# Attention with ones beside the values, turned blocks for its normalisation, and a new order of the first stage

## The chip, the cores and the metric

The kernel runs on the eight cores of one Trainium2 chip. Each core has two of the sixteen batches and works alone; nothing is exchanged. The metric is the device time of the slowest core in microseconds. A core has five engines that run their own instruction lists and wait for each other by semaphores: TensorE (PE), VectorE (DVE), ScalarE (ACT), GpSimd (POOL) and SyncE (SP), which here issues the loads.

## The reference, cut

One decoder layer for x of (16, 128, 256) and a context of the same shape: causal self-attention with LayerNorm, residual and LayerNorm; cross-attention on an RMS-normed x with a mask on keys and a sigmoid gate, residual and LayerNorm; then a mixture of 8 experts, 2 of them taken, with a shared expert, residual and LayerNorm.

```python
Xn = layernorm(x) * ln_g + ln_b
Q, K, V = Xn @ Wq + bq, Xn @ Wk + bk, Xn @ Wv + bv        # 16 heads of 16
A = softmax(where(causal, Q @ K.T / 4, -inf))
r = x + (A @ V) @ Wo + bo;  x1 = layernorm(r)
xr = rmsnorm(x1);  A = softmax(where(mask, (xr @ wq.T) @ (ctx @ wk.T).T / 4, -inf))
x2 = layernorm(x1 + sigmoid(xr @ wg.T) * ((A @ (ctx @ wv.T)) @ wo.T))
w = top-2 softmax of x2 @ gate_w.T
y = x2 + sum_e w_e * (gelu(x2 @ wd_e.T + bd_e) @ wu_e.T + bu_e) + shared(x2)
out = layernorm(y)
```

## The kernel before

Every tile has 128 tokens (or 128 rows of keys) on its partitions. The two batches of a core, b = 0 and 1, go through the same stages in turn: attention a (self) of 0, attention a of 1, attention b (cross) of 0, attention b of 1, then the experts of 0 and of 1. Each engine's list is written by hand at the end of its block, for instance L385 to L417 for ScalarE, L613 to L654 for VectorE; a number behind a name is the batch, so `attended(0, 1)` is attention a of batch 1.

The scores of all 16 heads of one batch fill four of the eight PSUM banks, the tensor `S`, with 32 rows of q and k for a group of heads. The other four banks are `GA` and `GB`, one of each for a batch. So only one attention can be in `S` at a time. For each of the four attentions:

- `causal_a` or `masked_b` writes a mask into `S` (start of the accumulation), and `high_products` (L717) adds rough scores from the upper halves of q and k, with queries as rows. `maxima` (L474) reduces `S` over the keys to a negated maximum per query and head: 2048 elements a partition on VectorE.
- `turn_maxima` and `scores` (L753) turn the maxima and write the exact scores, with keys as rows, with the maxima added through `head_row`. For attention a, head groups 2 and 3 get the mask `later` first.
- `weights` (L341) takes the exponentials on ScalarE, into `e`. For attention a, groups 0 and 1 are masked afterwards by GpSimd, `drop_later_keys` (L249).
- `attend` (L777): eight fp32 matmuls of 32 columns of ones give the sums of the weights, each repeated for its 16 rows (`GA`), and sixteen give the products with the values (`GB`). Heads come in pairs, padded with 16 zero columns.
- `attended` (L479): reciprocal of 256 sums, then a multiplication, gives `o_t`.

After attention a, `residual_a` (PE, L801) puts x plus bias into `GA` by an identity matmul, `out_a` adds the projection, and VectorE computes two variances (`mv_r`, `mv_a`), GpSimd two inverse roots, VectorE the two normalised tensors `xr` and `x1`. `turn_xr`, `normed_b`, `query_b` and `queries_b` make q of attention b. A similar identity matmul (`residual_c`) starts the sum of the experts.

Ahead of all this PE runs twelve matmuls on a constant tile (`keep_clock`, L682). SyncE issues the loads in the order of L192 to L208; the two masks are the eighth and ninth, and `row_bc` (three bias rows sent to all partitions) the eleventh:

```python
load(mask_u8[:, :, :].rearrange("p b k -> p (b k)"), mask_rows_in.to_broadcast([P, NB * P]), mask_ld)
load(maskc_u8[:, :], mask_cols_in, mask_ld)
load(wo_a[:, :, :], wo_a_in, woa_ld)
load(row_bc[:, :, :].rearrange("p a n -> p (a n)"), rows_in.to_broadcast([P, 3 * D]), rows_ld)
```

GpSimd's list waits for `row_bc` in `value_bias(0)`, which stands ahead of `drop_later_keys(0)`.

## Time and profile before

| what | value |
|---|---|
| median of 3 runs | 72.02 us (71.68 to 72.24) |
| the profiled execution: its time, and the span of its slowest core | 72.19 us, 69.9 us (core 3) |
| spans of the eight cores | 68.2 to 69.9 us |
| PE busy (share of the span) | 56.6 us (81%) |
| VectorE | 43.0 us (61%) |
| ScalarE | 21.8 us (31%) |
| GpSimd | 14.8 us (21%) |

The span runs from the first to the last instruction of a core; the time of the execution includes some 2.3 us around it. Busy shares are means over the span. In the rows below GB or GA is one of the PSUM banks, a form such as 128x16 bf16<-128x2048 f32 is output and input, and an fp32 matmul is recorded twice, once for each pass.

### The profile page before, as it was taken

Reading aid. Unit: us, or ns where it says so; the run is one execution under the profiler, and the core shown is the slowest. Engines: PE = TensorE matmul, PEld = TensorE weight load, DVE = VectorE, ACT = ScalarE, POOL = GpSimd, SP = SyncE. Lnnn points to the kernel's source line nnn. Section 1 sums busy time; section 2 is a strip of 40 time slices with the busy share of each in tenths; the row PEclk is TensorE's granted clock in tenths of the full one; section 3 lists DMA queues with packets and bytes.
Section 4 is the critical chain, followed back from the end, with each engine's and each line's share of the span. In section 5 each row is a group of like instructions: output and inputs, shape, how many; then the busy total and the mean of one; then the engine's idle time right before and its main releaser. Section 6 shows DMA issues by size and latency. Waiting matters only on the chain.

```text
span 69.9 us, 1612 instructions; the slowest of 8 cores (68.2 to 69.9 us)
## 1 busy us (share of the span) xinstructions
PE 56.6 (81%) x646; PEld 42.2 (60%) x646; DVE 43.0 (61%) x110; ACT 21.8 (31%) x46; POOL 14.8 (21%) x38
## 2 busy tenths in 40 slices
PE   3996999999279998696985994963999999999600
PEld 1342989786058756574853764642798779988300
DVE  4635449706609985379968499955488773534530
ACT  2802242357310223800037400059703620190000
POOL 5932000000794007600034000034000060003030
PEclk9999999999999999999999999999999999999996
DMA  0958950049994000000000000000000000000102
GB/s 0 244 85 214 328 186 14 1 158 407 410 395 167 23 0 5 0 0 0 0 0 9 0 0 0 0 9 0 0 0 0 0 0 0 0 9 0 68 7 75
DMA packets 2822, 4.92 MB, mean 70 GB/s; under 512 B 768, under 2 KB 1408, under 8 KB 2816
## 3 DMA queue, kind: packets, MB, share of 16 engines
q1 hardware_dynamic: 2672, 4.83, 21.7%
q8 instruction: 5, 0.08, 0.5%
q10 hardware_dynamic: 144, 0.01, 0.2%
q14 instruction: 1, 0.01, 0.0%
HBM read 4.57 MB, written 0.26 MB: 69 GB/s over the span
## 4 chain that ended last, share of the span: by engine, by line
PE 37%; DVE 19%; DMA 17%; SPq 7%; POOL 6%; issue 5%; ACT 4%; POOLq 1%; DVEq 1%
DMA row_bc<-in_rows 17%; SPq L190 7%; DVE nm L476 6%; PE GA L782 6%; PE GA L895 5%; DVE rec L482 5%; PE GB L663 3%; ACT e L344 3%; PE GA L950 3%; PE GB L788 2%; PE GA L669 2%; POOL rs_r L221 2%; PE GA L663 2%; PE S L764 2%; DVE x L434 2%
## 5 line engine op out<-in xcount | busy, mean ns | idle before, releaser
L476 DVE TENSOR_REDUCE nm<-S 128x16 bf16<-128x2048 f32 x4 | 9.1, 2286 | 1.0 <-PE S L723 0.9
L482 DVE RECIPROCAL rec<-GA 128x256 f32<-128x256 f32 x4 | 7.0, 1757 | 3.8 <-PE GA L782 3.8
L339 ACT ACTIVATE nmt<-GB 128x128 bf16<-128x128 bf16 x4 | 1.1, 280 | 15.0 <-PE GB L751 15.0
L686 PE MATMUL S<-warm_bf 128*128 128x512 bf16 x12 | 4.1, 516 | 1.1 <-DVE warm_bf L593 1.1
L344 ACT ACTIVATE e<-S,key_bias 128x1024 f32<-128x1024 f32 x4 | 4.2, 1111 | 1.5 <-PE S L773 1.5
L221 POOL TENSOR_TENSOR rs_b<-mv_b,neg_half 128x1 f32<-128x1 f32 x2 | 1.1, 548 | 16.6 <-DVE mv_b L431 16.6
L344 ACT ACTIVATE e<-S 128x1024 f32<-128x1024 f32 x4 | 3.9, 1022 | 1.8 <-PE S L773 1.8
L895 PE MATMUL GA<-t,wdn 128*128 128x128 f32 x32 | 4.1, 277 | 0.0
L895 PEld LDWEIGHTS GA<-t,wdn 128*128 128x128 f32 x32 | 4.0, 192 | 0.1
L247 POOL TENSOR_TENSOR v_a<-v_a,row_bc 128x256 f32<-128x256 f32 x2 | 1.4, 724 | 10.7 <-DMA row_bc<-in_rows 10.7
L782 PE MATMUL GA<-e,den_a 128*32 128x256 f32 x32 | 2.1, 385 | 1.8 <-POOL e L253 1.8
L221 POOL TENSOR_TENSOR rs_r<-mv_r,neg_half 128x1 f32<-128x1 f32 x2 | 1.1, 547 | 11.2 <-DVE mv_r L492 11.2
L686 PEld LDWEIGHTS S<-warm_bf 128*128 128x128 bf16 x12 | 1.4, 126 | 3.3 <-issue 1.9
L471 DVE TENSOR_SCALAR q_b<-GB,parity 128x256 f32<-128x256 f32 x4 | 1.8, 479 | 2.6 <-PE GB L663 2.6
L663 PE MATMUL GB<-t,wb 128*128 128x128 f32 x16 | 2.3, 286 | 1.2 <-DVE t L464 1.2
L377 ACT ACTIVATE h<-GA,vecs 128x128 f32<-128x128 f32 x8 | 2.3, 368 | 2.8 <-PE GA L895 2.8
L669 PE MATMUL GB<-wb,o_t 128*128 128x256 f32 x8 | 2.2, 401 | 1.1 <-DVE o_t L485 1.1
L663 PEld LDWEIGHTS GB<-t,wb 128*128 128x128 f32 x16 | 1.9, 191 | 1.7 <-issue 0.9
L221 POOL TENSOR_TENSOR rs_c<-mv_c,neg_half 128x1 f32<-128x1 f32 x2 | 1.1, 548 | 8.5 <-DVE mv_c L431 8.5
L663 PE MATMUL GB<-t,wa 128*128 128x128 f32 x16 | 2.2, 281 | 0.6 <-ACT t L310 0.6
L782 PE MATMUL GA<-e,den_b 128*32 128x256 f32 x32 | 2.1, 385 | 0.6 <-ACT e L344 0.6
L782 PEld LDWEIGHTS GA<-e,den_a 128*32 128x32 f32 x32 | 0.8, 109 | 2.8 <-POOL e L253 2.3
(164 smaller groups left out, 131.0 us busy)
## 6 DMA issues: line engine op xcount, KB each, us to landing
wb<-in_wb SPq DMA_DIRECT2D x2, 512.0 KB, 10.7
wa<-in_wa SPq DMA_DIRECT2D x3, 256.0 KB, 5.5
wdn<-in_wdn SPq DMA_DIRECT2D x1, 584.0 KB, 10.1
wup<-in_wup SPq DMA_DIRECT2D x1, 512.0 KB, 9.1
row_bc<-in_rows SPq DMA_DIRECT2D x1, 384.0 KB, 11.8
x_in<-in_x SPq DMA_DIRECT2D x2, 128.0 KB, 3.1
c_t<-in_ctx SPq DMA_DIRECT2D x1, 256.0 KB, 5.9
wo_a<-in_wo_a SPq DMA_DIRECT2D x1, 256.0 KB, 11.5
```

Of the source, the lines that this page charges most:

```text
L190: sp.dma_start(dst, src).then_inc(loaded, 16)
L221: gp.tensor_tensor(rs[b][:, :], mv[b][:, 1:2], neg_half[:, 0:1], ALU.pow).then_inc(rs_ok[b], 1)
L344: ac.activation(e[b][:, 2 * j:2 * j + 2, :, :, :].rearrange("p r c a q -> p (r c a q)"), S[:, 2 * j:2 * j + 2, :, :, :].rearrange("p r c a ...
L377: last = ac.activation(h[b][:, j, :], GA[b][:, j * P:(j + 1) * P], ACT.Gelu, bias=bd_col[:, j:j + 1])
L476: v.tensor_reduce(nm[b][:, :, 0:HP], S[:, :, :, :, :].rearrange("p r c a k -> p r (c a) k"), op=ALU.max, axis=AX.X, negate=True).then_inc( ...
L482: v.reciprocal(rec[b][:, :], GA[b][:, 0:HALF]).then_inc(rec_ok[b], 1)
L663: last = mm(dst, w[:, k, m * P:(m + 1) * P], src[:, k, :], start=(k == 0), stop=(k == KC - 1))
L669: last = mm(dst, src[:, k, :], w[:, k, :], start=(k == 0), stop=(k == KC - 1))
L686: mm(bank(r).rearrange("p (n k) -> p n k", k=P), warm_bf[:, :], warm_bf[:, :].unsqueeze(1).to_broadcast([P, 4, P]), start=True, stop=True)
L782: last = mm(chunks(GA[b][32 * r:32 * r + 32, 0:HALF]), den[:, a:a + 2, :].rearrange("p a d -> p (a d)"), e[b][:, r, :, a, :], start=(a == ...
L895: last = mm(GA[b][:, j * P:(j + 1) * P], wdn[:, k, j * P:(j + 1) * P], t3[b][:, k, :], start=(k == 0), stop=(k == KC - 1))
L950: last = mm(up_bank(b), hc[b][:, j, :], wup[:, j, :], start=False, stop=(j == EC - 1))
```

## The change

**Attention.** The values of one head (16 columns) and 16 columns of ones form one stationary of 32 columns. Sixteen matmuls in place of 24 then give products and sums together, 512 columns of `GB`, laid out so that VectorE can turn blocks of 32x32: `attended` turns 512 columns, takes the reciprocal of the 16 sums that each query now has, multiplies 256 and turns back.

**Masks.** Two patterns, `later_4` and `causal_4`, are cut from the old ones by 32 small matmuls and two ScalarE copies; `in_tiles` writes each into `S` with sixteen 32x32 matmuls for all four groups, so GpSimd's masking of `e` goes. The key mask comes by four small DMAs from ScalarE's queue, and its columns by two matmuls.

**Bias rows and residuals.** `row_bc` has two rows, stored 128 times in memory, and is loaded before `wo_a`. The bias of the shared expert moves into a row of `wsu`. ScalarE copies the residuals into the bank instead of PE's identity matmuls. GpSimd makes `x1` from `xr`. ScalarE makes `q_b`.

**Order.** Ten clock-keeping matmuls instead of twelve at the start, seven more in two places later (three ahead of `gate_b(1)`, four ahead of `turn_x2(0)`); the first stage, key and value projections of attention b, and the last stage are listed otherwise.

```diff
-            load(mask_u8[:, :, :].rearrange("p b k -> p (b k)"), mask_rows_in.to_broadcast([P, NB * P]), mask_ld)
-            load(maskc_u8[:, :], mask_cols_in, mask_ld)
+            load(row_bc[:, :, :].rearrange("p a n -> p (a n)"), rows_in, rows_ld)
             load(wo_a[:, :, :], wo_a_in, woa_ld)
-            load(row_bc[:, :, :].rearrange("p a n -> p (a n)"), rows_in.to_broadcast([P, 3 * D]), rows_ld)
...
+            def norm_a(b):
+                pool.wait_ge(rsa_ok[b], 2)
+                pool.wait_ge(xr_ok[b], 1)
+                gp.tensor_scalar(x1[b][:, :], xr[b][:, :], sd_r[b][:, 0:1], rs_a[b][:, 0:1], ALU.mult, ALU.mult).then_inc(x1_ok[b], 1)
...
-            def drop_later_keys(b):
-                pool.wait_ge(e_ok[b], job(0, 0))
...
+            act.wait_ge(fill_ok, 2)
+            for r in range(NR):
+                act.dma_start(mask_u8[32 * r:32 * r + NB, :], mask_in).then_inc(mask_ld, 16)
...
+            def patterns():
+                act.wait_ge(four_mm, 1)
+                ac.activation(later_4[:, :, :].rearrange("p i k -> p (i k)"), GA[1][:, :], ACT.Copy).then_inc(four_sb, 1)
+                ac.activation(causal_4[:, :, :].rearrange("p i k -> p (i k)"), GB[1][:, :], ACT.Copy).then_inc(four_sb, 1)
...
+            def residual_a(b):
+                act.wait_ge(xbo_ok[b], 1)
+                act.wait_ge((vb_sb[0], vr_sb[1])[b], 1)
+                ac.activation(GA[b][:, 0:D], x_bo[b][:, :], ACT.Copy).then_inc(res_ok[b], 1)
+
+            def residual_c(b):
+                act.wait_ge(x2_ok[b], 1)
+                act.wait_ge((h_ok[0], e_ok[1])[b], (1, job(1, NJ - 1))[b])
+                ac.activation(up_bank(b), x2[b][:, :], ACT.Copy).then_inc(res_ok[b], 1)
+
+            def queries_b(b):
+                act.wait_ge(qb_mm[b], 1)
+                for a in range(2):
+                    last = ac.activation(q_b[b][:, :, a, :], chunks(GB[b][:, 0:HALF]), ACT.Copy, scale=parity[:, a:a + 1])
+                last.then_inc(qb_sb[b], 1)
...
             def attended(n, b):
-                dve.wait_ge(sum_mm[b], n + 1)
-                v.reciprocal(rec[b][:, :], GA[b][:, 0:HALF]).then_inc(rec_ok[b], 1)
-                dve.drain()
                 dve.wait_ge(att_mm[b], n + 1)
-                v.tensor_tensor(flat(o_t[b][:, :, :]), GB[b][:, 0:HALF], rec[b][:, :], ALU.mult).then_inc(o_ok[b], 1)
+                v.transpose(o_q[b][:, :, :].rearrange("p g x -> p (g x)"), GB[b][:, :])
+                dve.drain()
+                v.reciprocal(rec[b][:, :], o_q[b][:, :, DH])
+                dve.drain()
+                v.tensor_tensor(o_n[b][:, :, :], o_q[b][:, :, 0:DH], rec[b][:, :].unsqueeze(2).to_broadcast([P, NH, DH]), ALU.mult)
+                dve.drain()
+                v.transpose(flat(o_t[b][:, :, :]), o_n[b][:, :, :].rearrange("p g d -> p (g d)")).then_inc(o_ok[b], 1)
...
+            def keep_busy(n):
+                for _ in range(n):
+                    mm(GA[0][:, :].rearrange("p (n k) -> p n k", k=P), warm_bf[:, :],
+                       warm_bf[:, :].unsqueeze(1).to_broadcast([P, 4, P]), start=True, stop=True)
+
+            def behind_sums(n):
+                pe.wait_ge(vb_sb[1], 1)
+                keep_busy(n)
...
+            def in_tiles(pattern):
+                for i in range(NR):
+                    for r in range(NR):
+                        g = slice(32 * r, 32 * r + 32)
+                        mm(S[32 * i:32 * i + 32, r, :, :, :].rearrange("p c a k -> p (c a) k"), identb[g, g],
+                           pattern[g, i, :].unsqueeze(1).to_broadcast([32, 4, P]), start=True, stop=False,
+                           skip_group_check=True)
...
             def causal_a(b):
+                pe.wait_ge(four_sb, 2)
+                if b == 1:
+                    pe.wait_ge(e_ok[0], job(0, 1))
+                in_tiles(causal_4)
...
             def attend(n, b):
-                for a in range(2):
-                    for r in range(NR):
-                        last = mm(chunks(GA[b][32 * r:32 * r + 32, 0:HALF]), den[:, a:a + 2, :].rearrange("p a d -> p (a d)"),
-                                  e[b][:, r, :, a, :], start=(a == 0), stop=(a == 1))
-                last.then_inc(sum_mm[b], 1)
+                v_ = (v_a, v_b)[n]
+                o = GB[b][:, :].rearrange("p (c g a q) -> p c a g q", c=KC, g=NR, a=2)
                 for c in range(KC):
                     for a in range(2):
                         for r in range(NR):
-                            last = mm(GB[b][32 * r:32 * r + 32, c * P:(c + 1) * P],
-                                      v_[b][:, NR * c + r, a:a + 2, :].rearrange("p a d -> p (a d)"), e[b][:, r, c, a, :],
-                                      start=(a == 0), stop=(a == 1))
+                            last = mm(o[32 * r:32 * r + 32, c, a], v_[b][:, 2 * (NR * c + r) + a, :],
+                                      e[b][:, r, c, a, :].rearrange("p (g q) -> p g q", g=NR), start=True, stop=True)
...
             def key_b(b):
-                pe.wait_ge(vr_sb[b], 1)
+                    pe.wait_ge(vr_sb[0], 1)
+                else:
+                    pe.wait_ge(gate_ok[0], 1)
```

VectorE, from the queries of batch 0 to the residual's statistics, before (`nm0` and `nm1` are the maxima of the two batches, M1 and M2 of the prediction):

```order
L476 TENSOR_REDUCE nm0<-S 128x4x4
L455 SCALAR_TENSOR_TENSOR q_a1<-GB1,vecs,parity 128x256 x2
L575 CAST mask_f<-mask_u8 128x256
...
L586 TENSOR_SCALAR key_bias<-counted 128x2
L482 RECIPROCAL rec0<-GA0 128x256
L485 TENSOR_TENSOR o_t0<-GB0,rec0 128x256
L476 TENSOR_REDUCE nm1<-S 128x4x4
L426 BN_STATS parts<-GA0 128x6
```

The same place after:

```order
L502 TENSOR_REDUCE nm0<-S 128x4x4
L603 CAST mask_f<-mask_u8 128x128
...
L488 SCALAR_TENSOR_TENSOR q_a1<-GB1,vecs,parity 128x256 x2
...
L502 TENSOR_REDUCE nm1<-S 128x4x4
L508 STREAM_TRANSPOSE o_q0<-GB0 128x512
L510 RECIPROCAL rec0<-o_q0 128x16
L512 TENSOR_TENSOR o_n0<-o_q0,rec0 128x256
L514 STREAM_TRANSPOSE o_t0<-o_n0 128x256
L459 BN_STATS parts<-GA0 128x6
```

The maxima of batch 1 moved from behind the normalisation of batch 0 to ahead of it.

PE, from the masks of batch 1's attention a to the projection of batch 0, before (`e0` are the exponentials of batch 0, `wb` holds attention b's weights):

```order
L738 MATMUL S<-causal,identb 128x512 x4
L782 MATMUL GA0<-e0,den_a 32x256 x8
L788 MATMUL GB0<-e0,v_a0 32x128 x16
L663 MATMUL GA1<-c_t,wb 128x128 x4
L723 MATMUL S<-k_a1,q_a1 128x128 x16
L669 MATMUL GA1<-wb,c_t 128x256 x2
L805 MATMUL GA0<-x_bo0,identf 128x256
L810 MATMUL GA0<-wo_a,o_t0 128x256 x2
L751 MATMUL GB1<-identb,nm1 128x128
```

The same place after:

```order
L807 MATMUL S<-causal_4,identb 32x512 x16
L779 MATMUL S<-k_a1,q_a1 128x128 x16
L863 MATMUL GB0<-e0,v_a0 32x4x32 x16
L698 MATMUL GA1<-wa,t1_1 128x256 x2
L830 MATMUL GB1<-identb,nm1 128x128
L807 MATMUL S<-later_4,identb 32x512 x16
L843 MATMUL S<-q_a1,k_a1 128x256 x8
L852 MATMUL S<-nmt1,head_row 128x128 x16
L881 MATMUL GA0<-wo_a,o_t0 128x256 x2
```

The products that M2 reduces moved ahead of attention, the projection of batch 0 behind the scores of batch 1, and the keys and values of attention b for batch 1 (`c_t,wb`) left this place: they stand behind the gate of batch 0 now.

## Rows read from the trace of the kernel before

**Rows 1.** Cores: span and mean granted TensorE clock.
```profile
core 0: 69.5 us, clock 0.992
...
core 3: 69.9 us, clock 0.992
```

**Rows 2.** Chain of waits of core 3: start us, us, what.
```profile
2.16 0.43 SPq L190
...
5.98 11.82 DMA row_bc<-in_rows
...
17.88 0.72 POOL v_a L247
18.60 1.06 POOL e L253
...
19.70 1.07 PE GA L782 x16
```

**Rows 3.** DMA issues of core 3: what, count, KB each, median us to landing.
```profile
wa<-in_wa SPq DMA_DIRECT2D x3, 256.0 KB, 5.5
...
row_bc<-in_rows SPq DMA_DIRECT2D x1, 384.0 KB, 11.8
...
maskc_u<-in_mask_cols SPq DMA_DIRECT2D x1, 0.2 KB, 11.6
```

**Rows 4.** Window 11 to 12 of core 3: busy us of engines, PEclk, DMA share, GB/s.
```profile
11.00:12.00 1.00, 1.00 (x9) 0.95 (x8) 1.00 (x1) 0.38 (x1) 0.00 (x0) 1.00 0.03 7
```

**Rows 5.** Timeline of core 3: start us, us, engine, line, [idle before <-releaser].
```profile
1.12 4.14 PE L686 MATMUL S<-warm_bf 128*128 128x512 bf16 x12 [1.12 <-DVE warm_bf L593]
...
10.51 2.29 DVE L476 TENSOR_REDUCE nm<-S 128x16 bf16<-128x2048 f32 x1 [0.95 <-PE S L723]
...
15.13 1.94 ACT L344 ACTIVATE e<-S 128x1024 f32<-128x1024 f32 x2 [0.72 <-PE S L773]
...
23.13 2.29 DVE L476 TENSOR_REDUCE nm<-S 128x16 bf16<-128x2048 f32 x1
...
33.16 2.28 DVE L476 TENSOR_REDUCE nm<-S 128x16 bf16<-128x2048 f32 x1
...
42.69 2.28 DVE L476 TENSOR_REDUCE nm<-S 128x16 bf16<-128x2048 f32 x1
...
46.60 2.12 ACT L344 ACTIVATE e<-S,key_bias 128x1024 f32<-128x1024 f32 x2 [0.75 <-PE S L773]
...
51.76 0.42 DVE L485 TENSOR_TENSOR o_t<-GB,rec 128x256 f32<-128x256 f32 x1
...
52.76 1.13 PE L669 MATMUL GB<-wb,o_t 128*128 128x256 f32 x4
...
63.94 1.89 PE L950 MATMUL S<-wup,hc 128*128 128x256 f32 x8
```

**Rows 6.** Timeline of core 0, the first matmuls, the first turn, the first maxima.
```profile
1.12 5.30 PE L686 MATMUL S<-warm_bf 128*128 128x512 bf16 x12 [1.12 <-DVE warm_bf L593]
...
7.47 0.27 PE L675 MATMUL GA<-identf,xn 128*128 128x128 f32 x1
...
12.03 2.29 DVE L476 TENSOR_REDUCE nm<-S 128x16 bf16<-128x2048 f32 x1 [0.95 <-PE S L723]
```

**Rows 7.** Timeline of core 3, from the residual's statistics to the query.
```profile
25.67 0.43 DVE L426 BATCH_NORM_STATS2 parts<-GA 128x6 f32<-128x256 f32 x1 [0.25 <-PE GA L810]
...
27.04 0.55 DVE L434 TENSOR_SCALAR xr<-GA,mv_r,rs_r 128x256 f32<-128x256 f32 x1 [0.58 <-POOL rs_r L221]
...
28.77 1.13 PE L663 MATMUL GB<-t,wb 128*128 128x128 f32 x8 [0.70 <-DVE t L464]
```

**Rows 8.** Groups by line, core 3: busy us, mean ns, idle before.
```profile
L482 DVE RECIPROCAL rec<-GA 128x256 f32<-128x256 f32 x4 | 7.0, 1757 | 3.8 <-PE GA L782 3.8
...
L317 ACT ACTIVATE k_a<-GA,vecs 128x128 f32<-128x128 f32 x4 | 1.2, 365 | 0.4 <-PE GA L663 0.4
...
L723 PE MATMUL S<-k_b,q_b 32*128 32x128 bf16 x32 | 0.8, 214 | 0.0
```

More of the change, by code:

```diff
@@ L246, in value_bias @@
                 pool.wait_ge(vr_sb[b], 1)
-                gp.tensor_tensor(v_a[b][:, :, 0::2, :], v_a[b][:, :, 0::2, :], pairs(row_bc[:, 2, :]), ALU.add).then_inc(va_sb[b], 1)
-            def drop_later_keys(b):
-                pool.wait_ge(e_ok[b], job(0, 0))
-                weights = e[b][:, 0:2, :, :, :].rearrange("p r c a q -> p (r c a) q")
-                gp.affine_select(out=weights, in_=weights, compare_op=ALU.is_ge, fill=0.0, base=0, pattern=[[0, HJ], [1, P]],
-                                 channel_multiplier=-1).then_inc(em_ok[b], 1)
+                gp.tensor_tensor(v_a[b][:, :, 0:DH], v_a[b][:, :, 0:DH], heads(row_bc[:, 1, :]), ALU.add).then_inc(va_sb[b], 1)
             gp.memset(identf[:, :], 0.0)
@@ L756, in scores @@
                 pe.wait_ge(nm_ok[b], n + 1)
-                masked = (2, 3) if n == 0 else ()
-                for r in masked:
-                    mm(every_head(r), identb[:, :], later[:, :].unsqueeze(1).to_broadcast([P, 4, P]), start=True,
-                       stop=False, skip_group_check=True)
+                if n == 0:
+                    if b == 0:
+                        pe.wait_ge(four_sb, 1)
+                    in_tiles(later_4)
                 for c in range(KC):
@@ L763, in scores @@
                         g = slice(32 * r, 32 * r + 32)
-                        mm(S[:, r, c, :, :], k[b][g, c, :], q[b][g, c, :, :], start=(c == 0 and r not in masked), stop=False,
+                        mm(S[:, r, c, :, :], k[b][g, c, :], q[b][g, c, :, :], start=(n == 1 and c == 0), stop=False,
                            skip_group_check=True)
@@ L969, in _ @@
             scores(0, 0)
+            key_a(1)
+            mask_columns()
             value_b(0)
+            causal_a(1)
+            maxima_a(1)
+            attend_a(0)
             value_a(1)
-            causal_a(1)
-            attend_a(0)
-            key_b(1)
-            maxima_a(1)
-            value_b(1)
-            residual_a(0)
-            out_a(0)
             turn_maxima(0, 1)
             scores(0, 1)
+            out_a(0)
+            attend_a(1)
             turn_xr(0)
+            masked_b(0)
             query_b(0)
-            attend_a(1)
-            masked_b(0)
+            gate_b(0)
             maxima_b(0)
-            residual_a(1)
-            gate_b(0)
+            key_b(1)
             out_a(1)
+            value_b(1)
             turn_maxima(1, 0)
@@ L995, in _ @@
             maxima_b(1)
+            behind_sums(3)
+            gate_b(1)
             out_b(0)
-            gate_b(1)
             turn_maxima(1, 1)
             scores(1, 1)
+            behind_sums(4)
             turn_x2(0)
@@ L1003, in _ @@
             down(0, (0, 1))
+            down(0, (2, 3))
+            out_b(1)
             shared_down(0)
-            out_b(1)
-            down(0, (2, 3))
+            turn_comb(0)
             spread(0)
-            turn_comb(0)
-            residual_c(0)
             up_shared(0)
-            turn_x2(1)
             up(0, 0)
             up(0, 1)
+            turn_x2(1)
+            up(0, 2)
             logits(1)
-            up(0, 2)
             down(1, range(EC))
+            shared_down(1)
+            spread(1)
             turn_comb(1)
-            spread(1)
-            shared_down(1)
             up(0, 3)
-            residual_c(1)
             up_shared(1)
@@ L1054 @@
         ("ctx", A(ctx_2048).reshape(CORES, NB, P, KC, P).transpose(0, 4, 1, 3, 2)),
-        ("mask_rows", mask.reshape(CORES, 1, NB * P)),
-        ("mask_cols", mask.reshape(CORES, NB, P).transpose(0, 2, 1)),
+        ("mask", mask.reshape(CORES, NB, P)),
     ]
```

281 lines of the change are left out of this document (147 added, 134 removed).

## Prediction

> **What bounds the kernel now.** I read the cores first: core 3 is the slowest with 69.9 us and core 0 has 69.5, both at a granted clock of 0.992 [rows 1]. Then the chain of waits: it starts with a transfer. `row_bc`, issued at 5.98, lands 11.8 us later, at 17.8; GpSimd then adds the value bias and masks the weights, and only at 19.70 can attention start, with its sums, 1.07 us [rows 2]. The DMA view shows the same wait from its side: the one-byte mask columns take 11.6 us to land, and in the microsecond from 11 to 12, when these loads are outstanding, the core moves 7 GB/s [rows 3, 4]. Last the timeline. Four reductions of 2.29 us (the score maxima; I call them M1 to M4) each occupy the whole of S and divide the program into stretches. On core 3 they start at 10.51, 23.13, 33.16 and 42.69, and the last `up` matmul ends at 63.94 + 1.89 = 65.83 [rows 5]. So the stretches last 10.5, 12.6, 10.0, 9.5 and 23.1 us. No engine is full in any of them; each is a chain that passes from PE to VectorE to ScalarE, and the sum has to be made along this chain.
>
> **Start to M1 (10.51 us before).** Twelve clock-keeping matmuls and four causal ones stand ahead of the first turn. Now ten stand there, and the mask patterns are cut (32 small matmuls) while ScalarE and VectorE work on the turned x. The twelve took 4.14 on core 3 [rows 5], cold ones 0.43 apiece (512 columns at 1.2 GHz) and the last at 0.21; six matmuls of that width fewer let the turn come about 1 us earlier, as soon as `xn` is there. The next gate is a transfer: the wk piece of `wa`, issued at 2.2, with 5.5 us to land [rows 2, 3], so 7.7. From there key projection 1.1 (a projection of the same eight passes took 1.13, [rows 7]), two key copies 0.65 and products 0.40 [rows 8], and gaps of 0.15 give M1 at 10.0: **0.5 us earlier**. ScalarE has four more DMA issues of some 0.4 us ahead of its table load and two copies of 512 columns (0.6 each); both lie in the wait for wk. If an issue took twice that, the turned x would come 0.6 later, still ahead of wk.
>
> **M1 to M2 (12.6 us before).** Before, VectorE does the masks, then waits for attention to normalise batch 0, and only then reduces M2. Now M2 stands first, and needs only the exponentials of batch 0. The chain: M1 2.29; from its end to the exponentials 1.63 as in the last stage (44.97 to 46.60, [rows 5]), plus 0.45 for sixteen 32x32 mask matmuls; exponentials 1.95 [rows 5]; the two key copies of batch 1, now behind them on ScalarE, 0.65 (2 x 365 ns, less the overlap of neighbours, [rows 8]); products 0.40; gaps 0.2. Sum 7.55: **5.05 us earlier**. Covered: the mask work, six operations, none dearer than the 0.42 of a 256-wide multiply, so at most 2.5 us in the 5.3 between M1 and M2; its bytes now come by ScalarE's own queue. `row_bc` is issued two places earlier, at about 4.1; with between 5.5 and 11.8 us to land, the two ends of [rows 3], it is there between 9.6 and 15.9, I take 12, and it is needed by 17. Masking on GpSimd (1.06) is gone. What queues behind the new wait `e_ok0` for causal_a(1) on PE is maxima_a(1), attend_a(0) and value_a(1), none due earlier. If `row_bc` still landed at 17.8, attend_a(0) would start at 18.6 in place of 17.65, push value_a(1) and turn_maxima(0,1) behind it, and cost 0.5.
>
> The sixteen mask matmuls are not in the trace. Sixteen row-tiled bf16 matmuls of 128 columns take 0.40 [rows 8], the attention sums, eight fp32 ones of 256 columns in two passes, 1.07 [rows 2]. A gain over leaving them out is excluded; I take 0.45, nearest in kind to the former, and the higher end costs 0.6 more at the two places of the chain (ahead of M2's exponentials and of M1's), 1.2 us. The Trainium skill (TensorE: Matmul & The Clock Gate, "Why this matters for your kernels") says that row and column tiles compose, sixteen of them finishing almost together. By that rule a mask block would hold PE for about 0.25 instead of 0.45, and the sum would be 0.4 us lower; no row of this trace has both tilings at once.
>
> **The normalisation.** Before: sums 1.07 (PE), reciprocal of 256 1.76, gap 0.09, multiply 0.42: 3.34 us from attention's start to `o_t` [rows 2, 5, 8]; the products hide under the reciprocal. After: products 1.06 (half of the columns of before in twice the matmuls of the sums, so their time), then four dependent operations. Turning 512 from PSUM: the maxima's 2286 ns for 2048 are near 1 ns an element plus 0.15 us, so 0.69; reciprocal of 16: 0.2; multiply 0.42; turning 256: 0.41; three drains 0.27. That is 2.0, and 3.1 in all: **0.25 us shorter** each time, with 1.04 us less of PE and 0.2 less of VectorE. The turning operation is in no row. Below it can't be quicker than 0.4 for both, above it could cost what the reciprocal costs, 1757/256 = 6.9 ns an element [rows 8], or 5.3 us for both. I take the copy-like rate, since it computes nothing. The Trainium skill (Vector Engine (DVE) Microarchitecture Reference, "The reshape front-end and per-opcode configuration") speaks for that end: a transpose is pipelined at one element per cycle and lane. No row here shows it.
>
> **M2 to M3 (10.0 us before).** Here the new order costs. M2 2.29, then normalisation 2.0 (attention has long waited), out_a 1.03, statistics to the end of `xr` 1.95 (25.64 to 27.59), turn 0.45, scale 0.42, query 1.13 [rows 7], the query copies, now on ScalarE, 0.8 (two of 256 columns, each near the 0.42 of such a multiply), products 0.40, gaps 0.3: 10.8, **0.75 later**. GpSimd now makes x1, needed only after M4. key_b(1), held back until the gate has left its bank, out_a(1) and value_b(1), three times about 1.1, run in M3's 2.29 and up to 0.6 after it; turn_maxima(1,0), which M3's end releases, stands behind them, but the 0.6 is mostly the tail of a matmul already issued: I add 0.1 to the next stretch.
>
> **M3 to M4 (9.5 us before).** M3 2.29, to the exponentials 1.7 (1.63 and that tenth), exponentials 2.12 [rows 5], products 1.06, normalisation 2.0, gaps: 9.25, **0.25 earlier**. The query copies of batch 1 end 1 us after the exponentials on ScalarE, long before the normalisation does. Seven matmuls on the warm tile are added here (0.22 each, three and four); PE has nothing else then, and they end before `o_t` and before x2 come, 0.9 and 0.4 us ahead. Behind them wait gate_b(1) and out_b(0), and the turn of x2; if that cover were gone they would cost their 0.65 and 0.9.
>
> **M4 to the end (23.1 us before).** Normalisation 0.3; out_b(1) no longer waits behind down and shared_down (0.55 between `o_t`, 52.18, and its start, 52.76, [rows 5]); two identity matmuls for the residuals leave PE, 0.4 each, for copies on ScalarE that fall into its gaps: **1.65 earlier**.
>
> **Sum.** 0.5 + 5.05 - 0.75 + 0.25 + 1.65 = 6.7 us on core 3. But core 3 was slowest for its late `row_bc`, and that is gone. Core 0 will lead: its M1 starts at 12.03, 1.5 later, mostly because its twelve first matmuls took 5.30 instead of 4.14 [rows 5, 6], all at 1.2 GHz by their 0.43 us. With ten its turn comes at 1.12 + 10 x 0.43 = 5.45 instead of 7.47; M1 followed 4.56 behind the turn there [rows 6], and 0.7 come on top for the 32 pattern matmuls, so M1 comes at 10.7, 0.7 behind core 3. The profiled execution took 72.19 us for its span of 69.9 (0.2 over the median of 72.02). 72.19 - 6.7 + 0.7 = **66.2 us**.
>
> **The rivals.**
> *Turning is slow.* At twice the copy's rate both turns cost 0.8 more, on the path in four places: 66.2 + 3.2 = 69.4. At the reciprocal's rate the four normalisations grow by 5.3 - 1.1 = 4.2 each: 66.2 + 16.8 = 83, slower than before. It decides at 6.0/4 = 1.5 us more per normalisation, when turning costs 3.4 ns an element instead of 1.4. For it: the operation is new and reads PSUM. Against: the DVE rows without a divide all stay near 1 ns an element.
> *The clock falls.* PE loses four sums and four residual products, and waits in new places. Core 3 was granted 1.00 in the microsecond of rows 4, and 0.992 over all. Where PE runs at 1.2 GHz, a projection on the path (1.13, of which 0.9 is columns, [rows 7]) takes 0.9 more. Four such pieces make 3.6, 69.8 us; seven make 6.3, 72.5 us.
> *The loads stay late.* Then `row_bc` costs its 0.5: 66.7. That is the case in which the new layout of the bias rows does not do what it says; the order would make up for it.
> *More is hidden.* Mask blocks at 0.25 and core 0 level with core 3: and half a microsecond of the gaps I put in gone: 66.2 - 0.4 - 0.7 - 0.5 = 64.6 or less.
>
> **How the numbers follow.** Forecast with its spread (64.6 to 68.2, holding the late loads and mask blocks of 1.07): 0.76. Below it: 0.05. Turning at up to twice the rate, 68.2 to 69.4: 0.08. Clock, near 69.8: 0.05, and 72 or more: 0.02. Turning at the reciprocal's rate: 0.04. The range runs from 64.6 to 69.0, where the dearer turns and the small clock loss begin. A measurement of this kernel tells 1% (0.7 us) from nothing. Faster by over 1% (under 71.3): 0.93; within: 0.02; slower: 0.05.
>
> **What would show it.** M2 about 7.5 us behind M1; `row_bc` landed by 13; the normalisation's four operations near 0.7, 0.2, 0.4 and 0.4 us; M2 to M3 longer than before, near 10.8; a granted clock of 0.98 or more; core 0 or another late starter the slowest. Wrong: M2 to M3 above 12, turns above 1.5 us, a stretch at half clock, or ScalarE, which has ten more copies, releasing M3 late.

## The result, and the profile after

The changed kernel takes 68.77 us (median of 4 runs, 67.80 to 69.97) beside 72.13 us for the kernel before (4 runs, 71.68 to 73.70). Some executions of any kernel are a few per cent longer, with a lower granted clock on some cores; ratios are taken from each kernel's fast runs alone, and this one is 0.947 (95% interval 0.942 to 0.953). The profiled execution took 68.02 us for a span of 65.9, where 66.2 us was forecast. Faster was right, and 68.02 and the median lie in the range (64.6 to 69.0), but 68.02 is 1.8 us more than the forecast sum, and two of the four runs, 69.52 and 69.97 us, lie above the range.

The cores first, which answer to [rows 1]. Core 0 was forecast to be the slowest, and is the first to end; core 7 is the slowest:

```profile
core 0: 64.3 us, clock 0.991
...
core 7: 65.9 us, clock 1.000
```

The timeline of core 7 gives the stretches, as [rows 5] did: the four reductions of the maxima, `out_b(1)`, and the last `up`.

```profile
9.58 2.29 DVE L502 TENSOR_REDUCE nm<-S 128x16 bf16<-128x2048 f32 x1 [0.60 <-PE S L779]
...
17.25 2.29 DVE L502 TENSOR_REDUCE nm<-S 128x16 bf16<-128x2048 f32 x1 [1.49 <-PE S L779]
...
30.27 2.29 DVE L502 TENSOR_REDUCE nm<-S 128x16 bf16<-128x2048 f32 x1 [0.69 <-PE S L779]
...
39.81 2.25 DVE L502 TENSOR_REDUCE nm<-S 128x16 bf16<-128x2048 f32 x1
...
49.21 1.05 PE L698 MATMUL GB<-wb,o_t 128*128 128x256 f32 x4
...
59.95 1.89 PE L1020 MATMUL S<-wup,hc 128*128 128x256 f32 x8
```

| stretch, us | before, core 3 | forecast | after, core 7 | after, core 0 |
|---|---|---|---|---|
| start to M1 | 10.51 | 10.7 (core 0) | 9.58 | 9.76 |
| M1 to M2 | 12.62 | 7.55 | 7.67 | 7.84 |
| M2 to M3 | 10.03 | 10.8 | 13.02 | 11.08 |
| M3 to M4 | 9.53 | 9.25 | 9.54 | 9.54 |
| M4 to the end of `up` | 23.14 | 21.5 | 22.03 | 22.03 |
| sum | 65.83 | 59.8 | 61.84 | 60.25 |

The start came 1.1 us earlier than forecast and the last two stretches took 0.3 and 0.5 us longer, but the large miss is one stretch, 2.2 us, and only on some cores. The chain of waits of core 7 has the place. Four of the 32 records of the first attention run, then TensorE waits 2.17 us for nothing that the profile shows, and then come the other 28:

```profile
17.21 0.41 PE GB L863 x4
17.62 2.17 issue
19.79 1.07 PE GB L863 x28
```

On core 0 the same matmuls pass in one piece, under M2 as planned, and M3 follows M2 by 11.08:

```profile
17.50 1.17 PE L863 MATMUL GB<-e,v_a 128*32 128x128 f32 x32
17.60 2.29 DVE L502 TENSOR_REDUCE nm<-S 128x16 bf16<-128x2048 f32 x1 [1.55 <-PE S L779]
...
28.68 2.29 DVE L502 TENSOR_REDUCE nm<-S 128x16 bf16<-128x2048 f32 x1 [0.69 <-PE S L779]
```

Core 5 has no pause either, and yet 11.52. There the multiply `o_n` takes 0.87 us instead of 0.43; it starts 0.02 behind an addition on GpSimd:

```profile
20.82 0.62 POOL L250 TENSOR_TENSOR v_b<-v_a,counted 128x256 f32<-128x256 f32 x1
20.84 0.87 DVE L512 TENSOR_TENSOR o_n<-o_q,rec 128x256 f32<-128x256 f32 x1
```

On core 0 the multiply starts first (20.91, the addition 20.92) and takes 0.43, and the addition takes 0.89. So of what M2 to M3 has above 11.08, up to 0.44 can be this meeting and not a pause.

Cores 0 and 5 have no pause; 1, 2, 3, 4, 6 and 7 have 1.62, 1.10, 0.80, 0.80, 0.3 and 2.17 us, always behind the same fourth record. No semaphore explains it: `e`, `v_a` and the ones were there, or the first four could not have run.

What TensorE seems to wait for stands in the DMA view, in the queue "instruction", with 16 KB a packet. The first such packet starts between 17.0 and 17.5 on core 7, and between 13.0 and 13.5 on core 0 (columns: packets, MB, share of the engines' time in that half microsecond):

```profile
q8 instruction: 1, 0.02, 12.0%
```

```profile
q8 instruction: 1, 0.02, 12.8%
```

The first packet passes at 13.0 to 14.0 on the two cores without a pause, and at 16.0 or later on the six with one, earliest (16.0) on the core with the shortest and latest (17.0) on the core with the longest. The end of the pause follows the packet too: in this profile and in those of after_again and more_loads below 19 cores pause, and each goes on 2.2 to 2.5 us after its packet has started (17.28 and 19.79 on core 7), while the five cores without a pause come to this place 2.3 us or more behind theirs. Until then the sixteen DMA engines carry the weights; from 13 to 16.5 core 7 moves 281 GB/s and the loads' queue is the only one in the view:

```profile
DMA packets 358, 0.98 MB, mean 281 GB/s; under 512 B 102, under 2 KB 102, under 8 KB 358
...
q1 hardware_dynamic: 358, 0.98, 87.3%
```

My reading: the next 16 KB of TensorE's own instructions queue behind the weight loads, and TensorE comes to the end of what it holds. The Trainium skill (Runtime: NRT & Kernel Launch, "Instruction fetch mechanics") has the blocks of 16 KiB and says that crossing from one to the next is mostly hidden. The blocks agree with the trace; hidden it is not here: 2.17 us of the slowest core.

The new operations, groups by line of core 7 (busy us, mean ns), beside [rows 8]:

```profile
L508 DVE STREAM_TRANSPOSE o_q<-GB 128x512 f32<-128x512 f32 x4 | 2.9, 714 | 5.0 <-PE GB L863 5.0
...
L514 DVE STREAM_TRANSPOSE o_t<-o_n 128x256 f32<-128x256 f32 x4 | 1.8, 446 | 0.3
...
L512 DVE TENSOR_TENSOR o_n<-o_q,rec 128x256 f32<-128x256 f32 x4 | 1.7, 426 | 0.3
```

And two timeline rows, the reciprocal of 16 on core 7 and, on core 0, a block of sixteen 32x32 mask matmuls:

```profile
38.61 0.25 DVE L510 RECIPROCAL rec<-o_q 128x16 f32<-128x16 f32 x1
```

```profile
16.71 0.43 PE L807 MATMUL S<-causal,identb 32*32 32x512 bf16 x16
```

The loads, beside [rows 3, 4]: `row_bc`, issued at 4.00, lands at 11.8, and the line of GB/s (40 slices of the span) has no hole any more.

```profile
row_bc<-in_rows SPq DMA_DIRECT2D x1, 256.0 KB, 7.8
```

```profile
GB/s 0 182 154 263 280 306 339 343 268 288 254 7 10 0 0 5 0 10 0 0 0 0 0 10 0 0 0 0 0 0 0 15 0 0 0 0 0 43 37 80
```

### The profile page after: what moved, and what is told of

Read it like the earlier page. It is cut to its first block, busy times and chain, and to the rows that moved or that the text cites. A ratio compares the mean times of both kernels' runs of the same rounds, so it can differ in the third digit from the quotient of the medians.

```text
span 65.9 us, 1679 instructions; the slowest of 8 cores (64.3 to 65.9 us)
## 1 busy us (share of the span) xinstructions
PE 54.0 (82%) x665; PEld 38.5 (58%) x665; DVE 38.8 (59%) x108; ACT 26.0 (39%) x56; POOL 13.6 (21%) x36
## 4 chain that ended last, share of the span: by engine, by line
PE 57%; DVE 14%; ACT 12%; issue 9%; DVEq 1%; POOLq 1%; POOL 1%; ACTq 0%
ACT e L351 9%; PE GB L863 7%; PE S L715 7%; PE S L843 7%; PE GA L698 6%; PE GA L692 6%; PE GB L692 5%; DVE nm L502 3%; PE GA L972 3%; PE GA L1020 2%; DVE o_q L508 2%; PE S L779 2%; PE S L807 2%; PE GB L993 2%; PE S L993 1%
## 5 line engine op out<-in xcount | busy, mean ns | idle before, releaser
L508 DVE STREAM_TRANSPOSE o_q<-GB 128x512 f32<-128x512 f32 x4 | 2.9, 714 | 5.0 <-PE GB L863 5.0
L863 PE MATMUL GB<-e,v_a 128*32 128x128 f32 x64 | 2.6, 275 | 3.2 <-issue 2.2
L863 PEld LDWEIGHTS GB<-e,v_a 128*32 128x32 f32 x64 | 1.8, 109 | 4.0 <-issue 2.6
L330 ACT ACTIVATE v_a<-GA 128x256 f32<-128x256 f32 x2 | 0.8, 384 | 5.7 <-PE GA L698 5.7
L371 ACT ACTIVATE q_b<-GB,parity 128x256 f32<-128x256 f32 x4 | 1.7, 472 | 3.3 <-PE GB L692 3.3
L863 PE MATMUL GB<-e,v_b 128*32 128x128 f32 x64 | 2.2, 276 | 0.7 <-ACT e L351 0.6
```

The lines of the kernel that those rows point to most:

```text
L508: v.transpose(o_q[b][:, :, :].rearrange("p g x -> p (g x)"), GB[b][:, :])
L863: last = mm(o[32 * r:32 * r + 32, c, a], v_[b][:, 2 * (NR * c + r) + a, :], e[b][:, r, c, a, :].rearrange("p (g q) -> p g q", g=NR), start ...
```

## The experiments

Every time is the median of a label's runs, every ratio is to the kernel before on the same chip. "End" is the end of the last `up`.

### The pause: the same kernel again, later loads, more loads, fewer instructions

**after_again**: no edit.

> The changed kernel itself, beside which the others of this chip are read. In its profile PE paused in the middle of attention a of batch 0, after four of the 32 records, on six of eight cores and for up to 2.2 us, with nothing the profile shows to wait for. Theory (fetch): the pause is PE waiting for its next instructions, whose transfer shares the DMA engines with the weight loads. Rival (place): it belongs to these matmuls and their operands. Both expect the same here: ratio to the kernel before 0.94 to 0.95, pauses at the same record on most cores, 0 to 2.5 us, M2 to M3 between 11.0 and 13.1 us.

Measured: 69.90 us (68.23 to 70.56), ratio 0.956 (0.934 to 0.978). Seven of eight cores pause, 0.52 to 1.62 us; core 0 does not, and its first instruction packet is at 13.5, the others' at 16.5 or later. On two cores the pause does more. Core 2, by windows (busy us of PE, PEld, DVE, ACT, POOL; PEclk, DMA share, GB/s) and PE's timeline:

```profile
19.00:20.00 1.00, 0.00 (x0) 0.00 (x0) 1.00 (x1) 0.00 (x0) 0.00 (x0) 1.00 0.03 5
20.00:21.00 1.00, 0.74 (x16) 0.74 (x19) 0.61 (x1) 0.00 (x0) 0.00 (x0) 0.64 0.00 0
21.00:22.00 1.00, 1.00 (x20) 0.73 (x12) 0.00 (x0) 0.00 (x0) 0.00 (x0) 0.50 0.06 16
22.00:23.00 1.00, 1.00 (x4) 0.80 (x3) 0.72 (x1) 0.00 (x0) 0.00 (x0) 0.50 0.00 0
```

```profile
20.26 1.92 PE L863 MATMUL GB<-e,v_a 128*32 128x128 f32 x28 [1.62 <-issue]
22.11 1.89 PE L698 MATMUL GA<-wa,t 128*128 128x256 f32 x4
```

The granted clock goes to 0.50, which is 1.2 GHz; the 28 records take 1.92 us in place of 1.07, the projection 1.89 in place of 1.13, and M2 to M3 takes 14.03. So the pause costs nearly its own length (1.94 of 2.17 us on core 7 of the first profile), and where the clock falls behind it some 1.3 us more (14.03 - 11.08 = 2.95 for 1.62). Of the ten runs of the changed kernel (these six and the four of the result) six have one or two cores at a mean granted clock of 0.961 to 0.975; of the ten of late_loads and late_loads_2, which have no pause in their profiles, one has such cores, at 0.955.

**late_loads**: SyncE holds the last four loads (wdn, bsd, wup, wsu) until `out_a(0)` has run.

```
+            sp.wait_ge(wo_mm[0], 1)
             load(wdn[:, :, :], wdn_in, wdn_ld)
```

> Only edit: SyncE waits for the projection of attention a, batch 0 (about 23 us), before it issues wdn, bsd, wup and wsu (1.2 MB, needed from 46 us on). Fetch theory: fewer loads stand with the instruction transfer, so no core pauses over 0.5 us in attention a of batch 0; M2 to M3 falls to 10.8 to 11.3 on every core, the slowest core's span from 65.9 to about 64.2, ratio to the changed kernel 0.97 to 0.98. Place theory: the pause stays, ratio 1.00.

Measured: 67.26 us (66.98 to 68.64), ratio 0.937 (0.931 to 0.942). No core pauses; M2 to M3 is 11.07 to 11.53 on all eight, the ends 60.08 to 61.12. The first instruction packet is at 13.5 or 14.0 on every core, and `attend_a(0)` is one piece everywhere, as on core 7:

```profile
18.02 1.17 PE L864 MATMUL GB<-e,v_a 128*32 128x128 f32 x32
```

**more_loads**: 512 KB more, into a tensor that nothing reads, ahead of the last four loads.

> Only edit: one further load of 512 KB into a tile that nobody reads, ahead of wdn. Fetch theory: the pause grows by up to the 1.5 us that 512 KB take at 340 GB/s, and shows on all eight cores or nearly; ratio to the changed kernel 1.01 to 1.03. Place theory: no difference, 1.00.

Measured: 69.96 us (69.21 to 70.14), ratio 0.973 (0.961 to 0.985). Six cores pause, 0.83 to 1.90 us, two do not. That all eight would, and that the pause would grow, was wrong, but the packets keep to the same times: 14.0 and 15.5 on the two that pass, 16.5 or 17.0 on the six.

**full_masks**: masks by four full matmuls, as before the change though now for all four groups of heads, without the patterns and their two copies.

```
-                in_tiles(causal_4)
+                in_full(causal)
```

> The 32 pattern matmuls, the two ScalarE copies and the 4 x 16 small mask matmuls are replaced by 4 x 4 matmuls over all 128 rows (0.21 us each, as before the change, though now for all four groups of heads). PE then passes 80 matmuls fewer before attention a of batch 0, which are some 160 records of its stream of 427. Fetch theory: that point of the stream is reached only after attention, when the loads are in, so the pause goes; against this stands 0.43 us more of PE at each of the two mask blocks of the chain, so M1 to M2 grows from 7.6 to about 8.4 and M2 to M3 falls to 11.3 to 11.7 (its own block adds the same); ratio to the changed kernel 0.98 to 1.00. Place theory: the pause stays and the ratio is 1.01 to 1.02.

Measured: 69.92 us (69.26 to 71.11), ratio 0.967 (0.959 to 0.975). No pause on any core, though the loads are those of the changed kernel and the first packet is as late, 17.0 to 18.5: with 68 small matmuls fewer up to there (32 for the patterns, three blocks of 16 that are 4 now) TensorE doesn't need it yet. M1 to M2 is 8.5 instead of 7.6, and the ends are 61.9 to 62.5. M2 to M3 is 11.4 instead of 11.1; but all eight cores have a multiply `o_n` of 0.78 us instead of 0.43 there, as core 5 had, which alone would give that much. So the small mask blocks give 0.9 us ahead of M2 and at most 0.4 ahead of M3, and take part of it back by bringing TensorE sooner to the end of its instructions.

**late_loads_2**: late_loads again.

> The late-loads kernel once more, beside the two above. Theory: 67.0 to 67.5 us, ratio to before 0.93 to 0.945, no pause of TensorE in attend_a(0) on any core and M2 to M3 between 11.0 and 11.6 on all eight. Rival (the first measurement was lucky): a pause of 0.5 us or more on some core, or a time near 68.2.

Measured: 67.59 us (66.81 to 67.81); no pause, M2 to M3 11.1 to 11.5. The kernel before took 72.6 to 74.8 beside it, six of its seven runs with a core at a mean clock of 0.952, so this label, ll_old_busy and before_attn_busy have no ratio; where I compare them, I take the 71.9 measured beside the others.

### The order: M2 ahead of the first attention

**ll_old_order**: late_loads with the order of before: `attended(0, 0)` ahead of `maxima(0, 1)` on VectorE, and on TensorE:

```
-            causal_a(1)
-            maxima_a(1)
             attend_a(0)
             value_a(1)
+            causal_a(1)
+            maxima_a(1)
```

> Late loads kept; VectorE again normalises batch 0 before it reduces M2, and TensorE runs attend_a(0) and value_a(1) ahead of causal_a(1) and maxima_a(1). Theory (the order moves M2 out from behind the attention, as the prediction priced it): M1 to M2 grows from the 7.6 us of the late-loads kernel by the attention and normalisation that now stand in front, to between 10.3 and 11.5; M2 to M3 loses the normalisation's 2.0 and falls from 11.1 to 11.5 to near 9.0; the last up ends 0.5 to 1.5 us later, near 61.5 to 62, and the ratio to the late-loads kernel is 1.01 to 1.02. Rival (the masks on their own queue and the short normalisation did it all, the order is neutral): M1 to M2 plus M2 to M3 stays at 18.7 to 19.0 and the time at 67.2.

Measured: 71.86 us, ratio 0.999 (0.994 to 1.004). All of the gain is gone, 4.6 us where I had expected 0.5 to 1.5. Two things add up. Where the clock holds, as on core 7, M2 comes 10.65 behind M1 and M3 another 10.83:

```profile
20.55 2.25 DVE L503 TENSOR_REDUCE nm<-S 128x16 bf16<-128x2048 f32 x1
...
31.38 2.29 DVE L503 TENSOR_REDUCE nm<-S 128x16 bf16<-128x2048 f32 x1 [0.69 <-PE S L780]
```

That is 21.5 for the 18.7 of late_loads. I had thought that M2 to M3 would fall to 9.0, because the normalisation of batch 0 leaves it; it hardly does, because M3 stands behind the attention of batch 1, whose chain starts with M2 in either order. Second, M2 now has nothing beside it on TensorE. Core 6 waits 2.59 us for it, and runs at 1.2 GHz for six microseconds:

```profile
22.95 0.29 PE L831 MATMUL GB<-identb,nm 128*128 128x128 bf16 x1 [2.59 <-DVE nm L503]
...
23.74 2.09 PE L844 MATMUL S<-q_a,k_a 32*128 32x256 f32 x16
```

```profile
22.00:23.00 1.00, 0.05 (x1) 0.06 (x1) 0.89 (x1) 0.00 (x0) 0.00 (x0) 0.73 0.00 0
23.00:24.00 1.00, 1.00 (x21) 0.45 (x25) 0.00 (x0) 0.56 (x2) 0.00 (x0) 0.50 0.00 0
...
28.00:29.00 1.00, 0.97 (x17) 0.65 (x20) 0.62 (x2) 0.24 (x1) 0.00 (x0) 0.50 0.00 0
```

Four of the eight cores lose the clock, three of them for some 3 us; all eight wait 2.58 or 2.59 us, core 7 too, which keeps its clock. **ll_old_busy** puts six matmuls on the constant tile into that wait:

```
+            pe.wait_ge(o_ok[0], 1)
+            for _ in range(6):
+                mm(GB[0][:, :]..., warm_bf[:, :], ...)
```

> Late loads, the old order on VectorE and TensorE as in ll_old_order, plus six clock-keeping matmuls in TensorE's wait for M2. Theory (old order costs 2.8 us in M1 to M3 on a core whose clock holds, and the rest of the 4.6 us by which ll_old_order is slower comes from the clock that falls in this wait): M1 to M3 is 21.4 to 21.6 on all cores, no 0.50 between 20 and 30 us, the last up of the slowest core ends near 63.9, the time is 69.8 to 70.3. Rival (the clock falls elsewhere or the order alone costs it all): 71 us or more, or 67.5 or less.

Measured: 70.10 us (69.85 to 70.74), no 0.50 between 20 and 30 us on any core, M1 to M3 21.5 to 22.1, ends up to 63.57. So the order is worth 2.5 us (beside the 67.59 of late_loads_2, on the same chip), and six matmuls whose results nobody reads 1.8 (beside ll_old_order, on another chip).

### The clock-keeping matmuls behind M3 and M4

**ll_no_busy**: late_loads without `behind_sums(3)` and `behind_sums(4)`.

> Late loads kept, without the seven clock-keeping matmuls behind M3 and M4. Theory (they lie in waits and only guard the clock): the stretches M3 to M4 (9.54) and M4 to the end of the last up (22.03) change by less than 0.2 us, and the time stays within 0.7 us of 67.2. Rival (TensorE's clock falls without them): the granted clock of some cores goes to its lower level behind M3 or M4, projections there take about 1.9 instead of 1.1 us, and the time grows by 1 to 3 us.

Measured: 74.15 us (69.89 to 74.48). Each of the six runs has cores that lose the clock. In the four at 74 us some go down to a mean of 0.81, which no profile explains; I go by the other two, 69.89 and 71.10, which are 2.6 and 3.8 us above late_loads: the rival. In the profiled run (69.89) cores 0, 3, 4 and 7 lose the clock behind M4. The ends are 63.5, 61.6, 63.8 and 63.2; the other four are at 60.3 to 61.0. Core 7:

```profile
43.00:44.00 1.00, 0.33 (x2) 0.29 (x2) 0.41 (x1) 1.00 (x2) 0.07 (x1) 0.73 0.00 0
44.00:45.00 1.00, 0.69 (x10) 0.34 (x12) 0.49 (x2) 0.98 (x2) 0.00 (x0) 0.50 0.00 0
...
50.00:51.00 1.00, 1.00 (x8) 0.97 (x7) 0.44 (x3) 0.17 (x1) 0.00 (x0) 0.86 0.00 0
```

### The normalisation alone

**before_attn**: the kernel before, with values and ones in one stationary and the turned-block normalisation, and nothing else.

```
-                v.reciprocal(rec[b][:, :], GA[b][:, 0:HALF])
+                v.transpose(o_q[b]..., GB[b][:, :])
+                v.reciprocal(rec[b][:, :], o_q[b][:, :, DH])
+                v.tensor_tensor(o_n[b]..., o_q[b][:, :, 0:DH], rec[b]..., ALU.mult)
+                v.transpose(flat(o_t[b]...), o_n[b]...)
```

> The kernel before with one part of the change: values and ones in one 32-column stationary, the result normalised in 32x32 turned blocks. Theory (prediction's term): 0.25 us less for each of four normalisations, measured after the change as 3.2 instead of 3.34, so 0.1 to 0.25 each: 0.4 to 1.0 us in all, ratio to before 0.985 to 0.995, M2 to M3 and M3 to M4 each 0.1 to 0.3 shorter. Rival A (the 1.04 us of sums that leaves TensorE counts in full at four places): 3 us or more, ratio 0.96. Rival B (the longer VectorE chain costs more than it gives): same or slower.

Measured: 72.84 us, ratio 1.013 (1.008 to 1.017): 1% slower. Yet on the six cores whose clock holds each stretch is shorter: 10.43, 9.83, 9.31 and 22.88 us, for 10.72, 10.03, 9.53 and 23.13 on most cores of before. That is 0.29, 0.20, 0.22 and 0.25, together 0.96 us. On cores 1 and 6 the clock falls behind M4, around the wait for the exponentials:

```profile
46.42 0.33 PE L675 MATMUL GA<-identf,x 128*128 128x128 f32 x1 [1.14 <-DVE x L433]
46.58 0.27 PE L675 MATMUL GB<-identf,x 128*128 128x128 f32 x1
47.49 1.85 PE L784 MATMUL GB<-e,v_b 128*32 128x128 f32 x32 [0.64 <-ACT e L343]
```

TensorE waited 1.15 and 0.63 us at that place before the change too. New is that it runs no sums, and that it waited 1.72 us for `o_t` ahead of M4's end, 1.06 before. The granted clock is 0.50 from 48 to 54, the ends are 66.8 and 67.0 instead of 64.3 and 64.5 (their M4 and 22.88), and every one of the four runs had a core at a mean clock of 0.952. The kernel before is not free of it: of its 19 runs beside this one four had such a core and a fifth one at 0.806. **before_attn_busy** adds to it the seven matmuls of the changed kernel, three behind the products of M4 and four behind the scores after it.

> The kernel before with values and ones in one stationary and the turned-block normalisation, plus three clock-keeping matmuls behind the products of M4 and four behind the scores that follow it, as the changed kernel has them. Theory (the 0.98 us that the new normalisation gives on a core whose clock holds is lost to a granted clock of 0.50 for six to seven microseconds behind M4, once the sums no longer fill TensorE): no core falls to 1.2 GHz before its last matmuls, the ends of the last up are all below 65, and the ratio to before is 0.98 to 0.99. Rival (the fall has another cause than TensorE's wait): one or two cores still show 0.50 between 44 and 55 us and the ratio stays at 1.01.

Measured: 71.03 us (70.14 to 71.48), 1.8 us less, though on another chip, where the kernel before had a core at 0.952 in six of seven runs; here none of four has. No core shows 0.50 ahead of its last matmuls. Seven ends are at 63.2 to 64.1; core 0 has 65.3, for a late M1 (12.06) and a hole in its loads, of which the next part tells. So the normalisation gives its 1 us only with matmuls that keep the clock. The kernel before with the seven matmuls alone was not run; part of the 1.8 us may be had without the new normalisation.

### The hole in the loads

**before_rows**: the kernel before, with the bias rows as a full 384 KB array, loaded ahead of the masks and `wo_a` (TensorE now waits for `wo_a` by itself).

```
+            load(row_bc[...], rows_in, rows_ld)
             load(mask_u8[...], mask_rows_in.to_broadcast([P, NB * P]), mask_ld)
             load(maskc_u8[:, :], mask_cols_in, mask_ld)
             load(wo_a[:, :, :], wo_a_in, woa_ld)
-            load(row_bc[...], rows_in.to_broadcast([P, 3 * D]), rows_ld)
```

> The kernel before with one part of the change: the bias rows come as a full 384 KB array, ahead of the mask loads and wo_a. Theory: row_bc lands by 13 us instead of 17.8, the attention of batch 0 starts when its weights are there, and M1 to M2 of the slowest core loses 0.5 to 1.2 us (12.6 before on core 3); ratio to before 0.985 to 0.995. Rival (the one-byte mask columns, which land 11.6 us after their issue, set the attention's start, and they are now later): M1 to M2 unchanged or longer, ratio 1.00 to 1.01.

Measured: 72.19 us, ratio 1.000 (0.995 to 1.004): the rival. `row_bc` lands after 7.8 us, and core 2 still has 12.72 us from M1 to M2; seven others have 10.72. In its chain the mask columns stand where `row_bc` stood [rows 2]:

```profile
5.30 11.62 DMA maskc_u<-in_mask_cols
```

The GB/s lines (slices of 1.75 us) have the same hole, of core 3 before the change:

```profile
GB/s 0 244 85 214 328 186 14 1 158 407 410 395 167 23 0 5 0 0 0 0 0 9 0 0 0 0 9 0 0 0 0 0 0 0 0 9 0 68 7 75
```

and of core 2 here:

```profile
GB/s 0 198 119 300 276 290 106 8 2 335 425 389 165 19 0 5 0 0 0 9 0 0 0 0 0 0 9 0 0 0 0 0 0 0 9 0 0 63 12 75
```

**before_masks**: the kernel before, with both mask loads issued by ScalarE behind `vecs`, at 1.2 us.

> The kernel before with its two mask loads (the broadcast rows and the one-byte columns) issued by ScalarE behind vecs, at 1.2 us, in place of SyncE's seventh and eighth place. All four profiles so far of kernels with the mask loads in SyncE's list show a dip of the core's transfers in the third sixth of the loads (12 to 13 us), to below 20 GB/s for two slices on one core in three of the four; none of five profiles of the changed layout has one. Theory (the mask loads in the midst of the large ones make the dip and the late core): no core below 150 GB/s in the slices from 8 to 15 us, M1 to M2 10.6 to 10.8 on all eight cores, the last up of no core ends behind 65.5, ratio to before 0.985 to 1.00. Rival (the broadcast of row_bc, or the list's order, makes the dip): one core again falls to below 20 GB/s and has M1 to M2 over 11.5.

Measured: 78.23 us (76.52 to 80.92), 6 us slower than before, which neither line expected, though M1 to M2 came out as the theory had it. And it tells what makes the hole: it moved with the masks. Core 1:

```profile
GB/s 1 138 109 130 313 320 381 369 328 266 101 8 0 0 9 0 4 0 0 0 0 9 0 0 0 0 9 0 0 0 0 0 0 0 9 0 0 22 48 70
```

The transfers are thin in the fourth slice now (5.6 to 7.4 us), on every core: 40 to 136 GB/s, once 202, where the eight cores of the kernel before have 214 to 283. The third slice is thin in both. x and wa come late, M1 starts at 12.1 to 15.5, and the first projections run partly at 1.2 GHz (core 1, 1.06 at full clock):

```profile
11.54 1.92 PE L663 MATMUL GA<-t,wa 128*128 128x128 f32 x8
```

Four cores also lose the clock behind M4, where TensorE waits 1.14 us, and take 24.7 to 26.3 us from M4 to the end instead of 23.1. M1 to M2 is 10.72 or 10.73 on all eight cores, since `row_bc` and the masks are in time. With the masks in SyncE's list the hole hits one core in three of four profiles (3 before, 2 in before_rows, 0 in before_attn_busy) for some 3.5 us, core 6 of before_attn falls to 36 GB/s in one slice (M1 to M2 12.01), and 28 of their 32 cores fall below 200 GB/s in one of the slices five to eight. In those slices of five profiles with the changed kernel's mask loads (after, after_again, full_masks, more_loads, late_loads) no core falls below 238.

## Why the prediction was right, and where it was wrong

**Start to M1** was forecast at 10.0, and 10.7 for core 0; the eight cores have 9.58 to 10.31. The added 0.7 for a late core 0 was wrong: its turn comes at 5.20 (7.47 before, [rows 6]), not after the others'. This 0.7 covered part of the next error in the sum, which otherwise would have missed by 2.5: the two errors met by luck.

**M1 to M2**, the main term: 7.55 forecast, 7.67 measured. The masks are hidden, and `row_bc` lands at 11.8 (12 forecast). But the 5.05 us were read from core 3. Six cores of before had 10.7 there; for them this stretch gave 3.1. The other 1.9 were the hole in the loads, and the time of the slowest core has them only when such a core leads. The reading of the profile as "late `row_bc`" was wrong: before_rows brings it early and gains nothing, the hole goes with the one-byte and broadcast mask loads (before_masks). That the changed kernel no longer has the hole belongs to its new mask load, which the prediction named only in passing.

**The normalisation**: 0.69, 0.2, 0.42, 0.41 forecast; 0.714, 0.25, 0.426, 0.446 measured. The term of 0.25 for each was right (0.96 for four, before_attn). That it can make the kernel slower by itself, through the clock, was the second rival with its mechanism, and it came true in before_attn. The prediction gave the seven added matmuls no value at all beyond "they end in time"; without them late_loads takes 69.9 us at best, 2.6 more (ll_no_busy).

**M2 to M3** is the step that failed: "10.8, 0.75 later", against 13.02 on core 7, and above 12 was written down as a sign of being wrong. Without the pause and with a multiply of 0.43 it is 11.08, 0.3 over, in gaps that I had put at 0.3 in all and that are 0.56. The other 1.9 are the pause. The step put nothing for TensorE's own instructions, and it said that attention "has long waited" when M2 ends; with the pause it starts its main part only at 19.79, after M2, and the normalisation runs at 20.90 instead of 19.5. In the trace of before the packet passes at 17.0 to 19.0 and no core pauses, since TensorE comes to that point later; what the new order does to that distance was nowhere in the prediction. The rival of the falling clock, near 69.8 us at 0.05, came about as time in two of the four runs (69.52 and 69.97). They were not profiled; their cores at 0.975 are like cores 2 and 4 of after_again, where the clock fell behind the pause.

**M3 to M4**: 9.25 forecast, 9.54 measured. `value_b(1)` holds TensorE until the turn at 32.94, 0.38 behind the end of M3; it was 0.06 in the kernel before, and I had added 0.1:

```profile
32.08 1.03 PE L698 MATMUL GA<-wb,c_t 128*128 128x256 f32 x4
...
32.94 0.22 PE L830 MATMUL GB<-identb,nm 128*128 128x128 bf16 x1
```

So the exponentials start 1.94 behind the end of M3 (34.50) and not 1.7, which is nearly all of the 0.29.

**M4 to the end**: 21.5 forecast, 22.03 measured. Normalisation and `out_b(1)` together were to give 0.85; `out_b(1)` starts 9.40 behind M4 instead of 10.07, which is 0.67. Behind it 0.44 are gained of the 0.8 for the two identity matmuls; I counted 0.4 each from their place in the order, and not all of that was on the path.

**The mask blocks** took 0.43 (0.45 forecast). The 0.25 that I had estimated by a rule of the Trainium skill (TensorE: Matmul & The Clock Gate, "Why this matters for your kernels"), that row and column tiles compose, did not show, though the sixteen do run side by side: one after another, at 0.22 us each, they would take 3.5. For the turns I had named the Trainium skill (Vector Engine (DVE) Microarchitecture Reference, "The reshape front-end and per-opcode configuration"), one element per cycle and lane. The rows fit one rate for both turns: 256 elements more cost 714 - 446 = 268 ns, 1.05 ns each, though the longer one reads PSUM and the shorter does not.

**What stays open.** That the late instruction packet causes the pause is not seen directly. It rests on the restart 2.2 to 2.5 us behind the packet on all 19 cores that pause; on the packet's time on 32 cores of four profiles (after, after_again, late_loads, more_loads): 13.0 to 15.5 without a pause, 16.0 or later with one, no exception; on full_masks, where TensorE comes later to that point; and on late_loads, which takes the pause away. Why the packet is early on one or two cores under the same loads, I don't know. Nor is it settled which of the two mask loads makes the hole, as they were only moved together, nor why the clock falls on some cores and not on others with the same wait.

The fastest of these kernels is late_loads: 67.3 and 67.6 us, 1.2 to 1.5 us under the 68.77 of the changed kernel, some 0.9 under those of its runs in which no core lost the clock (67.80 to 68.96), and 6.3% under before.

## What to carry to other kernels

Read a long wait from more than the slowest core before putting a price on it: here 1.9 of the 5.05 us were one core's bad luck with a transfer. When a change takes work from TensorE or cuts it into many small matmuls, ask for each of its waits whether the clock survives it, and whether large loads that nobody needs yet stand in front of its instructions; hold such loads back until a stretch without them. And try each part alone: the new normalisation alone was 1% slower, and was faster only together with seven matmuls whose results nobody reads.
